# Experts' second product with w2 as the stationary operand, three experts' results turned and mixed together

## What was changed

What it does:

- `expert_down` takes w2 as the stationary operand in pieces of 128 x 128 and moves the 68 columns of the hidden activation past it: 16 products for an expert (8 chunks of the hidden width by 2 halves d of the 256 outputs). The result lies with outputs as rows and slots as columns.
- For experts 0 to 2 (`SPLIT2`) it is taken from fp16 parts, 48 matmuls. Their w2 is split in the bank's stage: high halves by ACT (`second_hi`), low halves by DVE (`second_lo`). For these three ACT computes each gelu twice, as fp16 and as float32, and POOL subtracts the two for the low half (`h_lo`).
- Experts 3 to 7 stay in float32.
- Results are handled in groups of three experts (0-2, 3-5, 6-7). `collect` (DVE) adds b2 to a group, `turn_rows` (PE) turns it back to slots as rows, `rows_hi` (ACT) and `rows_lo` (DVE) apply the gate and split it, and one `mix` serves the group. The last group is added in float32, one tile scaled by DVE and the other by ACT.
- b2 is loaded as 16 more rows of the small tile that holds b1, by a DMA of its own near the start; the DMA that spread b2 over 68 partitions is gone. `own` holds only a tile's own slots, so POOL's clearing of it goes; the gates are found with a small mask (`slot_pick`), which POOL makes.
- Loads of the experts' weights are issued in another order: those of w2 for experts 4 to 6 once the split has read the earlier ones.

The core of it:

```diff
+    GE = 3
+    EGROUPS = [range(n, min(n + GE, E)) for n in range(0, E, GE)]
+    SPLIT2 = 3
...
             sp.dma_start(rw_sb[:, :], router_w).then_inc(rw_in, 16)
+            sp.dma_start(b1_sb[E * HC:E * HC + 2 * E, :], b2.rearrange("e (m p) -> (e m) p", p=P)).then_inc(b1_in, 16)
...
             def expert_down(e):
-                for m in range(HC):
-                    mm = pe.matmul(result_ps(e), h_act[:, e % 2, m, :], w2_sb[e % RING][:, m, :],
-                                   start=(m == 0), stop=(m == HC - 1))
+                n, q = divmod(e, GE)
+                if e < SPLIT2:
+                    pe.wait_ge(w2_lo, 2 * (e + 1))
+                    pe.wait_ge(h_hi, 2 * (e + 1))
+                    parts = [(w2_split[e][:, ww], h_split[:, hw, e % 2]) for ww, hw in ((0, 0), (1, 0), (0, 1))]
+                else:
+                    pe.wait_ge(w2_in[e % RING], 16 * (e // RING + 1))
+                    pe.wait_ge(hid_ok, 2 * (e + 1))
+                    parts = [(w2_sb[e % RING], h_act[:, e % 2])]
+                if n and q == 0:
+                    pe.wait_ge(yT_ok, 2 * n)
+                for d in range(2):
+                    for k, (weight, hidden) in enumerate(parts):
+                        if k == 2:
+                            pe.wait_ge(h_lo, 2 * (e + 1))
+                        for m in range(HC):
+                            mm = pe.matmul(outcome_ps(n, d)[:, :, q, :], weight[:, m, d * P:(d + 1) * P],
+                                           hidden[:, m, :].rearrange("p (j s) -> p j s", j=NJ),
+                                           start=(m == 0 and k == 0), stop=(m == HC - 1 and k == len(parts) - 1))
...
+            def turn_rows(n):
+                for d in range(2):
+                    pe.wait_ge(yT_ok, 2 * n + d + 1)
+                    for j in range(NJ):
+                        mm = pe.transpose(rows_ps(n, j)[:, d * P:(d + 1) * P], yT[n][:, d, j].rearrange("p e s -> p (e s)"),
+                                          ident[:, :])
...
+            def second_hi(e, pieces=range(2)):   # ACT
+                    act.mul(w2_split[e][:, 0, ms, :], w2_sb[e][:, ms, :], WSCALE).then_inc(w2_hi, 1)
+            second_hi(0)
             bank_norm(0, range(4))
...
             bank_turned(0, (2, 3))
+            second_hi(1)
             first_hi(1)
+            second_hi(2, [0])
             x1_turned(1)
+            second_hi(2, [1])
             bank_norm(1, range(4))
...
             for e in range(E):                   # DVE
                 if e + 1 < E:
                     add_b1(e + 1)
+                if e and e % GE == 0:
+                    rows_lo(e // GE - 1)
                 if e + 2 < E:
                     first_lo(e + 2)
-                dve.wait_ge(y_ps, e + 1)
...
+                if e % GE == GE - 1:
+                    dve.wait_ge(y_ps, e + 1)
+                    for d in range(2):
+                        collect(e // GE, d)
```

More of the change, by code:

```diff
@@ L742, in slot_probs, with turn_own @@
                 mm.then_inc(slot_ps, 1)
[L743 to L745 removed]
+            def turn_own(n):
                 for j in range(NJ):
[L747 removed]
+                    dst = bank(1, 2) if n == LAST else bank(1, 0)[:, n * TOK:(n + 1) * TOK]
+                    mm = pe.matmul(dst[0:SLOTS * len(EGROUPS[n]), j * P:(j + 1) * P], owned(n, j), ident16[:, :],
+                                   start=True, stop=True)
@@ L762, in mix @@
+            def mix(n):
+                pe.wait_ge(ownT_ok, 2)
                 for w in range(2):
-                    if w == 0:
-                        pe.wait_ge(y_hi, e + 1)
-                    else:
-                        pe.wait_ge(y_lo, e + 1)
                     for j in range(NJ):
-                        mm = pe.matmul(bank(1, 2 + j)[:, 0:D], ownT[:, e % 2, j * P:(j + 1) * P], y_split[:, e % 2, w, :],
-                                       start=(e == 0 and w == 0), stop=False)
@@ L854, in _ @@
             expert_up(0, slice(SLOTS, AS))
-            turn_own(0)
-            pe.wait_ge(slot_read, 1)
+            for n in range(LAST + 1):
+                turn_own(n)
+            pe.wait_ge(slot_read, 2)
             for e in range(E):
@@ L1245, in _ @@
             copy_attended(GROUPS - 2) if (STEPS - 1 - 10) // GT < GROUPS - 2 else None
+            second_lo(0)
             mean_square(0)
@@ new lines, in _, with collect, rows_lo @@
+            dve.wait_ge(slot_ok, 2)
+            dve.tensor_scalar(slot_prob[:, 0:NJ], slot_prob[:, 0:NJ], 1.0 / WSCALE, None, ALU.mult).then_inc(slot_ok, 1)
+            dve.wait_ge(slot_ok, 3)
+            def collect(n, d):
+                es = EGROUPS[n]
+                bias = b2T[:, d, es.start:es.stop].rearrange("p (a e b) -> p a e b", a=1, b=1).to_broadcast([P, NJ, len(es), SLOTS])
+                dve.tensor_tensor(yT[n][:, d], outcome_ps(n, d), bias, ALU.add).then_inc(yT_ok, 1)
+            def rows_lo(n):
+                dve.wait_ge(y_hi, NJ * (n + 1))
+                for j in range(NJ):
+                    dve.scalar_tensor_tensor(out=y_split[:, n, 1, j, :], in0=rows_ps(n, j), scalar=slot_prob[:, NJ * n + j:NJ * n + j + 1],
+                                             in1=y_split[:, n, 0, j, :], op0=ALU.mult, op1=ALU.subtract).then_inc(y_lo, 1)
```

246 lines of the change are left out of this document (150 added, 96 removed).

## The computation

```
x = x + xattn(layernorm(x), ctx)   # 16 heads of 64, 1024 keys of 128
x = x + bank(layernorm(x))         # gelu(scores / norm * sqrt(2048)) @ v, a bank of 2048 rows
x = x + moe(layernorm(x))          # 8 experts
# moe: each expert takes, from each of the 4 sequences, the 17 tokens with its highest router score
scores = softmax(x @ router_w.T)               # (4, 64, 8)
gate, sel = top_k(scores.swapaxes(1, 2), 17)
h = gelu(x[sel] @ w1 + b1)                     # 256 -> 1024
y = h @ w2 + b2                                # 1024 -> 256
out = zeros.at[sel].add(y * gate)
```

## Baseline

| | |
|---|---|
| median of 3 runs | 221.67 us |
| the profiled execution | 221.71 us, of which the span is 219.9 us |
| PE busy | 206.9 us, 94% of the span |
| DVE, ACT, POOL busy | 134.0, 142.2, 121.1 us |
| lines 757 and 730 (the experts' two products) in the chain that ended last | 12.6% and 5.8% of the span |
| TensorE's granted clock | 1.00 in every stretch |

### Profiler output for the unedited kernel

One profiled execution on the slowest core, in us unless ns is written; L12 is line 12 of the kernel. 1 busy time (PEld: TensorE's weight loads), 2 busy tenths in 40 slices (PEclk: granted clock), 3 DMA queues, 4 the chain that ended last, 5 costly groups with the idle time before them and its releaser, 6 DMA issues.

```text
span 219.9 us, 5347 instructions
## 1 busy us (share of the span) xinstructions
PE 206.9 (94%) x2187; PEld 155.9 (71%) x2187; DVE 134.0 (61%) x248; ACT 142.2 (65%) x249; POOL 121.1 (55%) x96
## 2 busy tenths in 40 slices
PE   6889999999998986999999999999899899999994
PEld 6645557787776855787788869875777877777762
DVE  2688896866858583546797602530669766666502
ACT  2588888897978873765477766505755976665310
POOL 2039897899999999577826993350444011111110
PEclk9999999999999999999999999999999999999999
DMA  5993998999999999999959998965000049973001
GB/s 182 322 404 134 185 203 182 210 143 239 215 210 236 253 225 181 220 169 199 145 132 385 347 223 167 377 237 197 0 3 0 6 156 348 316 207 126 3 0 48
DMA packets 68640, 41.44 MB, mean 188 GB/s; under 512 B 54652, under 2 KB 64580, under 8 KB 68420
## 3 DMA queue, kind: packets, MB, share of 16 engines
q1 hardware_dynamic: 68616, 41.10, 76.3%
HBM read 27.21 MB, written 0.26 MB: 125 GB/s over the span
## 4 chain that ended last, share of the span: by engine, by line
PE 65%; POOL 13%; DMA 7%; DVE 5%; ACT 4%; issue 2%; SPq 1%; POOLq 0%; ACTq 0%
PE ps L757 13%; PE ps L616 12%; PE ps L581 11%; POOL region L435 8%; PE ps L730 6%; PE ps L669 5%; PE ps L684 4%; DMA region_t<-region 4%; PE ps L518 3%; DMA region_a<-in_L_xattn_Wq_dram 3%; POOL region_v L446 2%; PE ps L637 2%; PE ps L648 2%; DVE nmax L1213 2%; PE ps L549 1%
## 5 line engine op out<-in xcount | busy, mean ns | idle before, releaser
L1213 DVE TENSOR_REDUCE nmax<-ps 128x1 f32<-128x1024 f32 x32 | 39.1, 1221 | 20.3 <-PE ps L581 20.3
L616 PE MATMUL ps<-region_t,region_c 128*128 128x128 f16 x768 | 47.6, 219 | 3.2 <-DMA region_t<-region 1.8
L616 PEld LDWEIGHTS ps<-region_t,region_c 128*128 128x128 f16 x768 | 45.0, 98 | 7.1 <-DMA region_t<-region 2.0
L581 PE MATMUL ps<-region_x,region_q 128*128 128x512 f16 x192 | 46.6, 379 | 0.3 <-DVE region_q L1054 0.2
L435 POOL TENSOR_TENSOR region<-region_p,region 128x1024 f16<-128x1024 f32 x19 | 40.6, 2142 | 9.0 <-ACT region L909 8.8
L924 ACT ACTIVATE region_p<-ps,nbias 128x1024 f32<-128x1024 f32 x32 | 35.8, 1119 | 14.0 <-DVE nbias L1215 14.0
L581 PEld LDWEIGHTS ps<-region_x,region_q 128*128 128x128 f16 x192 | 17.2, 98 | 17.7 <-issue 1.3
L1056 DVE TENSOR_TENSOR region_t<-ps,region_t 128x512 f16<-128x512 f32 x34 | 22.1, 685 | 7.2 <-ACT region_t L870 4.9
L508 POOL TENSOR_TENSOR region_t<-region_t 68x256 f16<-68x256 f32 x7 | 4.7, 670 | 38.5 <-ACT region_t L998 38.5
L909 ACT CAST region<-region_p 128x1024 f16<-128x1024 f32 x18 | 18.8, 1046 | 5.3 <-DMA region_t<-region 4.0
L870 ACT CAST region_t<-ps 128x512 f16<-128x512 f32 x26 | 13.9, 587 | 6.5 <-PE ps L518 6.5
(11 more groups left out here) (183 smaller groups left out, 374.8 us busy)
## 6 DMA issues: line engine op xcount, KB each, us to landing
region<-in_L_ffn_w_dram SPq DMA_DIRECT2D x4, 1024.0 KB, 8.0
region_k<-in_L_ffn_w_dram SPq DMA_DIRECT2D x4, 1024.0 KB, 10.0
region_q<-in_L_ffn_w_dram SPq DMA_DIRECT2D x4, 1024.0 KB, 11.6
region_c<-in_L_ffn_w_dram SPq DMA_DIRECT2D x4, 1024.0 KB, 8.1
ctx_in<-in_ctx_dram SPq DMA_DIRECT2D x4, 512.0 KB, 5.6
region_k<-in_L_attn_v_dram SPq DMA_DIRECT2D x1, 2048.0 KB, 12.7
region<-in_L_attn_k_dram SPq DMA_DIRECT2D x4, 512.0 KB, 5.3
region_a<-in_L_xattn_Wq_dram SPq DMA_DIRECT2D x2, 512.0 KB, 5.6
```

Source lines behind the costliest of these rows:

```text
L581: mm = pe.matmul(score_ps(g)[:, half * BANK:(half + 1) * BANK], qt[:, qw, b, 2 * t:2 * t + 2, :], ctxT[:, b % 2, cw, half * BANK:(half + 1 ...
L616: mm = pe.matmul(bank(1, PV)[:, q * P:(q + 1) * P], ctx_sb[:, b, cw, c], pT[:, g % TURNED, pw, c, :], start=(c == 0 and cw + pw == 0), sto ...
L1213: dve.tensor_reduce(nmax[:, g:g + 1], score_ps(g), AX.X, ALU.max, negate=True).then_inc(nmax_ok, 1)
```

## Expected

The prediction took PE alone to bound the experts' loop before the change. Experts and tail -2.35, bank +0.95, start +0.2 sum to -1.2: 221.7 to 220.5 us; the forecast's own range 219.7 to 221.5, overall 219.0 to 223.6.

## On the chip

New time over old: 0.995, so faster.

The changed kernel takes 220.89 us (median of 20 runs) against 221.66 us of the kernel before on the same chip (20 runs). The ratio is 0.995, with a 95% interval of 0.9933 to 0.9966: faster by 0.5%, at the edge of what can be told from no change; the two medians are 0.35% apart. 220.5 was predicted. The profiled execution took 221.22 us, its span 219.5.

The account below looks back on a forecast made before the run.

Parts of the forecast that it names:

- Float32 with w2 stationary is no gain in itself: expert_down of experts 3 to 7: 32 passes at 0.110 us, paced by weight loads, take 3.52 us, 0.06 longer than before.
- The wide-load rival: expert_down of experts 3 to 7: loads take 0.133 us each, 4.26 us an expert, 223.7 us in all; 14%.
- the one without overlap: expert_down of experts 3 to 7: loads and passes run in a row, 5.25 us an expert, 228.7 in all; 4%.
- DVE's round sets the pace of the fp16 turns: First experts' turns: add_b1 and first_lo behind expert_up make a 4.3 us round against 3.0 of PE work; PE waits 1.3.
- PE is the bound again from expert 5: Experts' loop: after a 0.45 us wait before expert_up(5), PE sets the pace at 5.0 us a turn, over DVE's 4.3.
- The bank pays 0.95: Bank's stage: second_hi(1) delays first_hi(1), POOL's split_first(1) and power, and PE's turn_x1(1); +0.95 us, between 0 and 1.5.
- The squares' part: Bank's stage: second_hi(0) ahead of the squares makes the last square some 0.5 us later, hidden because POOL is busy.
- The start: Start of kernel: SP's extra DMA issue of 0.56 us ahead of Wq's second half costs 0.2, between 0 and 0.6.
- The tail: From the last product to the last mix: collect, transposes and scaling take 1.4 us, making the tail 0.75 longer.

Follow-up runs that it names:

- Run 4: Changed kernel, with 12 of 16 float32 products of experts 3 to 7 moving only the first tile's 34 columns instead of 68: 229.34 us, ratio 1.0337.
- run 1: Changed kernel, with DVE running first_lo(e + 2) ahead of add_b1(e + 1) instead of behind it, in every turn: 219.46 us, ratio 0.9918.
- run 11: Changed kernel, half of first_lo on either side of the bias every turn, first_hi(1) ahead of second_hi(1), load of w1(7) held until first_lo(4): 216.71 us, ratio 0.9763.
- run 2: Changed kernel, with ACT running first_hi(1) ahead of second_hi(1) in the bank's stage: 219.75 us, ratio 0.9948.
- run 3: Changed kernel, with the second half of second_lo(0) on DVE moved later, ahead of residual1(1): 220.7 us, ratio 0.9974.
- run 5: Changed kernel, with b2's DMA issued behind Wq's second half instead of ahead of it: 220.4 us, ratio 0.9958.
- run 9: run 7, with the load of w1(7) held until first_lo(4) is done: 218.89 us, ratio 0.9863.
- run 6: Changed kernel without fp16 parts in the second product, all eight experts in float32: 230.24 to 231.18 us in the three runs that count, ratio 1.042.
- run 7: Changed kernel, with DVE running first_lo(e + 2) ahead of add_b1(e + 1) only from the second turn on: 220.23 us, ratio 0.9954.
- run 8: Changed kernel with the edits of run 7, run 2 and run 5 together: 219.31 us, ratio 0.9913.
- run 10: run 8, with the load of expert 7's first weights held as in run 9: 218.35 us, ratio 0.9853.

## Looking back

### Why the prediction came out, and which of its sizes were off

The forecast held: 220.5 against 220.89, inside its own range. That it lies so close is partly luck. The gain was 0.77 in the medians and 0.4 in the profiled execution instead of 1.2, and the table shows misses that cancel in part: 0.75 short in the turns and 0.29 at the start, 0.25 better in the other rows. By its steps:

- *Float32 with w2 stationary is no gain in itself.* Right. 32 passes take 3.52 to 3.60 us; 3.52 was taken from the router's load every 0.110. The wide-load rival (4.26) and the one without overlap (5.25) are out. A load here lasts 192 ns on its row, a pass comes every 0.110 to 0.113, so loads and passes do overlap. Run 4 shows that the stream is hidden: half the columns, 3.69 as before. The rule of the Trainium skill that the prediction cites, "TensorE: Matmul & The Clock Gate", Part 3, is contradicted by this trace as by the earlier trace rows.
- *DVE's round sets the pace of the fp16 turns.* Right, shown by runs 1 and 11: PE waits 1.03, 1.28 and 1.28 ahead of up(2), (3) and (4), each time released by `first_lo`, as the prediction had it. The round's size was 4.3; it measured 4.30, 4.47 and 4.46. The term that was short is `expert_up`: the prediction took the chain's 1.48, but DVE waits for the end of its last product, and the second half of the bias starts 1.71 after up's start. Over the rounds this is 0.4 of the 0.75 missing in the table.
- *PE is the bound again from expert 5.* Right; PE's wait ahead of up(5) was 0.21 (0.45 predicted), and the float32 turn is 5.09, not 5.0: an `expert_down` that stands ahead of an `expert_up` takes 3.60, not 3.5. With the rest of PE's list this is the other 0.35.
- *The bank pays 0.95.* 0.83. By run 2, 0.74 of it is the push of `first_hi(1)`. The squares' part didn't come: the last square (ACT's line 994) starts 5.38 us behind the first scores, before as after. `bank_power` did come 0.55 later, for a reason that the prediction lacks: DVE's low halves held up POOL's `split_first(0)` (4.59 for 4.22), which also started 0.17 later. By run 3 that was slack.
- *The start.* Mis-sized or not there: +0.49 in the one profile, but by run 5 and the starts listed there b2's issue is not seen to be its cause.
- *The tail.* 0.63 for 0.75.

Three things that the prediction did not reckon with moved the changed kernel little and the experiments much: DVE and POOL slow each other (run 3), PE's code waits behind the weights' loads (run 9), and PE's granted clock can fall inside the experts' stage (runs 1, 4 and 6).

### What to carry to other kernels

When work goes from the engine that bounds a loop, lay the next engine's list along the path from one turn to the next and look for an operation that stands behind a wait without needing it; splitting it round the wait took 2.6 us out of three turns here (from the second half of up(1) to `turn_rows`, 12.15 us in run 11 and 14.74 after the change). Then ask what runs beside the moved operation on the same memory, and which transfers it sets free at once: both took gain back, part of it in run 1 and all of it in run 7, until they were moved too.

### What the runs showed of the hardware

**DVE and POOL on SBUF.** In the bank's stage of after (timeline, columns as above):

```profile
124.23 5.50 POOL L489 TENSOR_SCALAR region_k<-region_k 128x1024 f32<-128x1024 f32 x2 [0.43 <-DMA region_k<-in_L_ffn_w_dram]
...
127.45 2.77 DVE L1118 SCALAR_TENSOR_TENSOR ctx_in<-region,ctx_in 128x1024 f16<-128x1024 f32 x2 [1.38 <-ACT ctx_in L1055]
...
143.41 2.13 POOL L493 TENSOR_TENSOR region_a<-region_k,region_a 128x1024 f16<-128x1024 f32 x1 [8.59 <-ACT region_a L1038]
...
146.41 1.22 DVE L1118 SCALAR_TENSOR_TENSOR region_p<-region_k,region_p 128x1024 f16<-128x1024 f32 x1
...
146.56 0.44 PE L679 MATMUL ps<-ident,xn 128*128 128x128 f32 x2 [0.74 <-DVE xn L1138]
146.58 3.04 POOL L493 TENSOR_TENSOR region_a<-region_k,region_a 128x1024 f16<-128x1024 f32 x1 [0.53 <-DVE xn L1138]
...
147.88 2.82 DVE L1118 SCALAR_TENSOR_TENSOR region_p<-region_k,region_p 128x1024 f16<-128x1024 f32 x1
```

Of the last two operations, POOL's takes 2.13 and DVE's 1.22 alone. POOL's second one (146.58) ends at 149.62, which is 1.99 after DVE's first ended (147.63), and DVE's second ends at 150.70, 1.08 after that: they ran one after the other. The Trainium skill, "SBUF — State Buffer", section "Who interferes with whom", says that a DVE operation with two operands in SBUF and a GpSimd operation that reads SBUF exclude each other for a whole instruction; here the trace agrees, and `h_lo` of run 1 (2.94 for 1.36) is in line with it. It doesn't bear this out for every GpSimd operation that reads SBUF: beside POOL's scaling, which has one operand (the row at 124.23), DVE's two took 2.77 instead of 2.35, and didn't wait for its end at 129.7. In run 3, where the scaling runs from 123.00 to 128.51, DVE's one took no longer than alone:

```profile
126.66 1.23 DVE L1118 SCALAR_TENSOR_TENSOR ctx_in<-region,ctx_in 128x1024 f16<-128x1024 f32 x1 [1.38 <-ACT ctx_in L1055]
```

**Code and weights.** Runs 7 to 10: a 16 KB packet of PE's code came only when the loads ahead of it were over, and PE stopped for 1.04 us (run 7) and 1.03 (run 8); with the second load held back the stop was gone. The Trainium skill, "Runtime: NRT & Kernel Launch", "Instruction fetch mechanics", has code fetched in blocks of 16 KiB, a cost it calls mostly hidden; the packet's size agrees, and that it is hidden holds only while the DMA engines have room.

**TensorE's clock.** It fell from 1.00 to 0.50 behind an idle time of PE of 1.79 us (run 1) and of 4.16 us (run 6), and in run 4 while PE was busy without a pause. It stayed at 1.00 through waits of 1.03 and 1.28 a turn (after) and 1.16 (run 7), but also through a longer one in the cross-attention of after, where all stretches from 84 to 91 us have 1.00:

```profile
87.62 1.51 PE L639 MATMUL ps<-region_t,region_c 128*128 128x128 f16 x24 [1.89 <-DMA region_t<-region]
```

So the length of the wait alone doesn't tell, and why the clock fell in run 1 stays open.
